# Mixing and band products of self-attention in four column tiles of 32, with the features in another order

**Profile.** The page is one execution under the profiler, slowest core; times in us unless marked ns, Lnnn a source line. Parts: engine busy times, 40 slices in busy tenths (PEclk is TensorE's granted clock), DMA queues, the critical chain, the costliest instruction groups (busy, mean ns, idle before and its releaser), DMA issues.

```text
span 852.9 us, 20803 instructions
## 1 busy us (share of the span) xinstructions
PE 805.5 (94%) x6837; PEld 605.5 (71%) x6837; DVE 654.1 (77%) x2466; ACT 609.7 (71%) x1595; POOL 427.7 (50%) x459
## 2 busy tenths in 40 slices
PE   9998999999999988999999999999999999999996
PEld 8876776766667766677777767667766777677785
DVE  4987778888998766777777667673888888985667
ACT  4547887888784367877877777774899999985341
POOL 2255667666644155254552534224665666425763
PEclk9999999999999999999999999999999999999999
DMA  9401761112103368977868688756122211100001
GB/s 321 157 25 45 224 194 51 55 60 81 70 15 124 124 216 269 295 218 242 277 205 268 215 247 255 239 177 212 42 66 67 66 66 66 64 2 1 26 25 50
DMA packets 105392, 115.64 MB, mean 136 GB/s; under 512 B 28589, under 2 KB 93869, under 8 KB 105030
## 3 DMA queue, kind: packets, MB, share of 16 engines
q1 hardware_dynamic: 104724, 113.97, 41.8%
q10 hardware_dynamic: 562, 0.35, 0.1%
HBM read 48.70 MB, written 51.82 MB: 118 GB/s over the span
## 4 chain that ended last, share of the span: by engine, by line
PE 46%; ACT 9%; DVE 5%; issue 3%; DMA 2%; POOL 1%; SPq 0%; DVEq 0%; ACTq 0%; POOLq 0%
PE bank L1544 7%; PE bank L242 6%; PE bank L250 4%; PE bank L2259 4%; PE bank L1559 3%; PE bank L2245 3%; ACT bias_area L2597 2%; PE bank L2276 2%; PE bank L1528 2%; PE bank L1585 2%; PE bank L1595 2%; PE bank L2309 2%; PE bank L2353 2%; PE bank L2347 2%; ACT Sx L1750 2%
## 5 line engine op out<-in xcount | busy, mean ns | idle before, releaser
L242 PE MATMUL bank<-x_feat,w_all_mats 128*128 128x256 f32 x384 | 92.7, 386 | 1.8 <-ACT q_full L358 0.6
L2994 POOL TENSOR_TENSOR bnd<-bnd,consts 128x60 f32<-128x60 f32 x64 | 18.1, 305 | 142.0 <-DMA bnd<-band_scratch 142.0
L242 PEld LDWEIGHTS bank<-x_feat,w_all_mats 128*128 128x128 f32 x384 | 70.5, 191 | 14.3 <-ACT rw L2639 3.8
L2597 ACT ACTIVATE bias_area<-bias_area,mq_two 128x256 f32<-128x256 f32 x128 | 66.2, 529 | 0.0
L1003 DVE COPY q_heads<-bank 128x512 f32<-128x512 f32 x64 | 42.0, 684 | 24.4 <-PE bank L717 24.4
L2773 DVE COPY q_heads<-bank 128x512 f32<-128x512 f32 x64 | 41.2, 683 | 23.2 <-PE bank L2259 23.2
L896 ACT ACTIVATE Sx<-Sx,mq 128x256 f32<-128x256 f32 x128 | 54.4, 498 | 5.4 <-DVE mq L995 5.4
L1750 ACT ACTIVATE Sx<-Sx,mq 128x256 f32<-128x256 f32 x128 | 54.3, 500 | 3.4 <-DVE mq L1848 3.4
L904 ACT ACTIVATE q_heads<-bank 128x512 f32<-128x512 f32 x64 | 37.8, 590 | 26.3 <-PE bank L717 26.3
L1856 DVE COPY q_heads<-bank 128x512 f32<-128x512 f32 x64 | 42.0, 684 | 17.0 <-PE bank L1544 17.0
L896 ACT ACTIVATE Pr<-Pr,mq 128x256 f32<-128x256 f32 x128 | 54.4, 502 | 0.9 <-DVE mq L995 0.9
(11 more groups left out here) (309 smaller groups left out, 2384.8 us busy)
## 6 DMA issues: line engine op xcount, KB each, us to landing
dist<-skew_scratch SPq DMA_DIRECT2D x64, 296.0 KB, 4.1
skew_scratch<-rw SPq DMA_DIRECT2D x30, 588.0 KB, 4.5
bnd<-band_scratch SPq DMA_DIRECT2D x64, 108.0 KB, 2.6
band_scratch<-bias_area SPq DMA_DIRECT2D x32, 162.0 KB, 2.5
band_scratch<-bias_area SPq DMA_DIRECT2D x32, 148.0 KB, 2.1
skew_scratch<-dist SPq DMA_DIRECT2D x4, 1024.0 KB, 7.1
context_values<-dist SPq DMA_DIRECT2D x8, 512.0 KB, 2.6
v_two<-context_values SPq DMA_DIRECT2D x8, 512.0 KB, 4.3
```

The lines of the kernel that those rows point to most:

```text
L242: last = pe.matmul(dst[:, m * S:(m + 1) * S], w[:, k, m * P:(m + 1) * P], rhs[:, k, :], start=(k == 0), stop=(k == FT - 1))
L2597: last = act.activation(rows_of(n, g)[:, t, :], rows_of(n, g)[:, t, :], ACT.Exp, bias=mq_two[:, n % 2, g, t:t + 1], scale=-1.0, accum_out= ...
```

**Old kernel.**

| | before |
|---|---|
| time, median of 3 runs | 854.84 us (854.80 to 855.61) |
| span of the profiled execution | 852.9 us (no time of its own is listed beside the three) |
| mean granted TensorE clock | 0.996 of full speed |
| TensorE products busy | 805.5 us (94%) |
| TensorE weight loads busy | 605.5 us (71%) |
| VectorE busy | 654.1 us (77%) |
| ScalarE busy | 609.7 us (71%) |
| GpSimd busy | 427.7 us (50%) |

**Reference program.**

```python
q, k, v = (proj(W, b) for W, b in ((Wq, bq), (Wk, bk), (Wv, bv)))     # (B, H, S, 16)
idx = jnp.clip(pos[None, :] - pos[:, None], -20, 20) + 20
attn1 = jnp.einsum('bhqd,bhkd->bhqk', q, k)
attn2 = jnp.einsum('bhqd,qkd->bhqk', q, rel_k[idx])
attn = jax.nn.softmax((attn1 + attn2) / scale, axis=-1)
w1 = jnp.einsum('bhqk,bhkd->bhqd', attn, v)
w2 = jnp.einsum('bhqk,qkd->bhqd', attn, rel_v[idx])
out = (w1 + w2).transpose(0, 2, 1, 3).reshape(B, S, E) @ Wo.T + bo
```

**Modification.**

`mix_heads` makes, for each half, four products with `mix` and four with `rel_mix`, each 32 wide and into its own column tile; `mix` shrinks from 256 to 64 columns and `rel_mix` from 512 to 32. The two pairs of heads of a tile lie side by side in it, and the rows of `Wo` and the entries of the value bias are put into the new order on the host. The second half goes to the second half of `o_bank` for every batch element but the last, and its mixing moves from the middle of the third round to behind that round's `weigh`. Its `scale` moves from between the first two `peaks` of VectorE's fourth round to behind all four. `turn_bands` of the second round's heads waits for `normed`.

```diff
@@ -263,11 +263,11 @@
             .rearrange("p t (e s v) -> p t e s v", e=H // 2, v=2)
         rel_all = sb("rel_all", [P, NREL])
         rel_blocks = sb("rel_blocks", [P, TT, H // FT * NB])
-        mix_parts = rw[:, 0, :, :, :].rearrange("p e w v -> p (e w v)")[:, 0:4 * P].rearrange("p (i n) -> p i n", i=2)
-        rel_parts = rw[0:2 * NBAND, 1, :, :, :].rearrange("p e w v -> p (e w v)")[:, 0:8 * P]\
+        mix_parts = rw[:, 0, :, :, :].rearrange("p e w v -> p (e w v)")[:, 0:P].rearrange("p (i n) -> p i n", i=2)
+        rel_parts = rw[0:2 * NBAND, 1, :, :, :].rearrange("p e w v -> p (e w v)")[:, 0:2 * VW]\
             .rearrange("p (i n) -> p i n", i=2)
-        mix = sb("mix", [P, 2 * P])
-        rel_mix = xn[0:2 * NBAND, :, :].rearrange("p t f -> p (t f)")
+        mix = sb("mix", [P, 2 * VW])
+        rel_mix = xn[0:2 * NBAND, 0, 0:VW]
         den = sb("den", [P, 2, TT, H])
         rl_wide = sb("rl_wide", [P, TT, D])
         consts = sb("consts", [P, S + 2 * TT * NPART + TT * NSTEP])
@@ -1291,7 +1291,7 @@
                         pool.tensor_tensor(mix[:, :], mix_parts[:, 0, :], mix_parts[:, 1, :], ALU.subtract)
                         pool.wait_ge(gx_mm, B)
                         pool.wait_ge(g_kept, B)
-                        pool.tensor_tensor(rel_mix[:, :], rel_parts[:, 0, :], rel_parts[:, 1, :], ALU.subtract)
+                        pool.tensor_tensor(rel_mix, rel_parts[:, 0, :], rel_parts[:, 1, :], ALU.subtract)
 
                     def relative_blocks():
 
@@ -2204,6 +2204,14 @@
 
                 return HP * (j // 2) + 2 * g + j % 2
 
+            def place(j, g):
+
+                return NQ * j + g
+
+            def mixed(b, m):
+
+                return o_bank[:, S:2 * S] if m == 1 and b < B - 1 else m_bank[:, 0:S]
+
             def pair_rows(n, u):
 
                 if n % 2 == 1:
@@ -2284,6 +2292,8 @@
                         j = n % NQ
                         pe.wait_ge(b_masked, n + 1)
                         pe.wait_ge(ot_sb, n + 1)
+                        if j == 1:
+                            ge(pe, normed, FT * (n // NQ))
                         for e in range(2):
                             for t in range(TT):
                                 i = TT * e + t
@@ -2344,15 +2354,17 @@
                         pe.wait_ge(ot_sb, NQ * b + 2 * (m + 1))
                         pe.wait_ge(bt_sb, NQ * b + 2 * (m + 1))
                         for e in range(2):
-                            pe.matmul(m_bank[:, 0:S], mix[:, e * P:(e + 1) * P], OTr[:, 2 * m + e, :],
-                                      start=(e == 0), stop=False)
+                            for u in range(2):
+                                r = VW * (2 * e + u)
+                                pe.matmul(mixed(b, m)[r:r + VW, :], mix[:, VW * u:VW * (u + 1)], OTr[:, 2 * m + e, :],
+                                          start=True, stop=False)
                         for e in range(2):
                             j = 2 * m + e
                             for u in range(2):
-                                c = (2 * e + u) * P + P // 2 * u
-                                last = pe.matmul(m_bank[P // 2 * u:P // 2 * (u + 1), 0:S], rel_mix[:, c:c + P // 2],
+                                r = VW * (2 * e + u)
+                                last = pe.matmul(mixed(b, m)[r:r + VW, :], rel_mix,
                                                  bT[0:2 * NBAND, 4 * j + TT * u:4 * j + TT * (u + 1), :],
-                                                 start=False, stop=(e == 1))
+                                                 start=False, stop=True)
                         last.then_inc(u_mm, 1)
 
                     def first_round(b, n):
@@ -2439,20 +2451,11 @@
                             scores(n + 1)
                             turn(n, 0)
                             turn(n, 1)
-                        if 1 <= b <= B:
-                            if b < B - 1:
-                                pe.wait_ge(r_sb, 4 * (b + 1) + 3)
-                            else:
-                                pe.wait_ge(normed, FT * (b - 1) + 1)
-                            mix_heads(b - 1, 1)
                         if b < B:
                             turn_bands(n - 2)
                             turn(n, 2)
                         if b < B - 1:
-                            if b >= 1:
-                                pe.wait_ge(normed, FT * b)
-                            else:
-                                pe.wait_ge(r_sb, 4 + 3)
+                            pe.wait_ge(r_sb, 4 * (b + 1) + 3)
                             rel_scores(b + 1, 3)
                         if b < B:
                             turn(n, 3)
@@ -2461,13 +2464,15 @@
                             project_q(b + 2)
                         if b < B:
                             weigh(n - 1)
+                        if b >= 1:
+                            mix_heads(b - 1, 1)
                         if b >= 2:
                             if b < B - 2:
                                 pe.wait_ge(q_sb, b + 3)
                             elif b == B - 2:
                                 pe.wait_ge(r_sb, 4 * B)
-                            elif b <= B:
-                                pe.wait_ge(normed, FT * b)
+                            else:
+                                pe.wait_ge(normed, FT * (b - 1) + 1)
                             pe.wait_ge(kept, b - 1)
                             transpose_tiles(pe, m_bank, x_tok[:, b - 2, :, :], xt_mm)
 
@@ -2591,7 +2596,7 @@
                 def _(act):
                     def exps(n, g):
 
-                        b, h = n // NQ, head(n % NQ, g)
+                        b, h = n // NQ, place(n % NQ, g)
                         for t in range(TT):
                             act.wait_ge(s_max, TT * (4 * n + g) + t + 1)
                             last = act.activation(rows_of(n, g)[:, t, :], rows_of(n, g)[:, t, :], ACT.Exp,
@@ -2809,7 +2814,7 @@
                     def scale(b, m):
 
                         dve.wait_ge(u_mm, FT * b + m + 1)
-                        dve.tensor_tensor(aT[:, m, :], m_bank[:, 0:S], rT[:, m, :], ALU.mult).then_inc(normed, 1)
+                        dve.tensor_tensor(aT[:, m, :], mixed(b, m), rT[:, m, :], ALU.mult).then_inc(normed, 1)
 
                     def clip(f):
 
@@ -2917,8 +2922,6 @@
                             peaks(n, 0)
                             if j == 1 and b < B - 1:
                                 copy_v(b)
-                            if j == 3 and b >= 1:
-                                scale(b - 1, 1)
                             peaks(n, 1)
                             if j == 1 and 2 <= b < B - 1:
                                 norm_begin(dve, y_steps, b - 2, y_mm, b - 1, m_bank, True, parts=(2,))
@@ -2937,8 +2940,8 @@
                                 norm_begin(dve, y_steps, b - 2, y_mm, b - 1, m_bank, True, parts=(1, 2))
                             if j == 1 and b < B - 1:
                                 copy_k(b + 1)
-                            if j == 2 and b >= 1:
-                                scale(b - 1, 0)
+                            if j >= 2 and b >= 1:
+                                scale(b - 1, j - 2)
                             if n >= 2:
                                 select_ot(n - 2)
                             if j == 3 and b == B - 1:
@@ -3235,6 +3238,9 @@
         for short, long in (("x0", "L0_xattn"), ("x1", "L1_xattn")):
             mats[f"{short}_W{c}"] = mats[f"{short}_W{c}"][:, paired]
             col[f"{short}_b{c}0"], col[f"{short}_b{c}1"] = halves(np.asarray(w[f"{long}_b{c}"])[paired])
+    mixed = np.arange(D).reshape(FT, 4, 2, DH).transpose(0, 2, 1, 3).reshape(-1)
+    mats["sa_Wo"] = mats["sa_Wo"][mixed]
+    col["sa_bv0"], col["sa_bv1"] = halves(np.asarray(w["L1_attn_bv"])[mixed])
     col["bz0"], col["bz1"] = halves(w["L0_attn_bz"].reshape(-1))
     col["bh0"], col["bh1"] = halves(w["L0_attn_bh"].reshape(-1))
     col["bg0"], col["bg1"] = halves(w["L0_attn_bg"])
@@ -3245,21 +3251,17 @@
         col[f"pair{i}"] = (np.arange(P) % 2 == i).astype(np.float32)
     rel_k, rel_v = w["L1_attn_rel_k"], w["L1_attn_rel_v"]
     col["rel_v_last"] = np.tile(rel_v[-1], P // DH)
-    mix = np.zeros((2, P, 2 * P), np.float32)
-    for e in range(2):
-        for g in range(4):
-            o, c = VW * g, e * P + VW * g + DH * e
-            for d in range(DH):
-                mix[0, o + d, c + d] = 1
-            mix[0, o + DH + 1:o + DH + 1 + NSTEP, c:c + DH] = rel_v[0]
-            mix[1, o + DH + 1:o + DH + 1 + NSTEP, c:c + DH] = rel_v[-1]
+    mix = np.zeros((2, P, 2 * VW), np.float32)
+    for g in range(4):
+        o, c = VW * g, DH * g
+        mix[0, o:o + DH, c:c + DH] = np.eye(DH)
+        mix[0, o + DH + 1:o + DH + 1 + NSTEP, c:c + DH] = rel_v[0]
+        mix[1, o + DH + 1:o + DH + 1 + NSTEP, c:c + DH] = rel_v[-1]
     rows_v = np.concatenate([np.repeat(rel_v[:1], NPART, 0), rel_v[1:NB]])
```

(10 more changed lines are left out.)

**After the run.** New time over old: 0.9829, so faster.

| | before | changed |
|---|---|---|
| time, median | 854.82 us (853.31 to 855.61, 4 runs) | 840.23 us (838.83 to 841.38, 4 runs) |
| ratio, 95% interval | | 0.9829 (0.9814 to 0.9845) |
| the profiled execution's own time and span | span 852.9 us | 838.83 us, span 837.0 us |
| TensorE products busy | 805.5 us | 788.8 us |
| rest of the span | 47.4 us | 48.2 us |

The change takes off 14.6 us, 1.7%. TensorE's busy time fell by 16.7 us, and the time in which it stood grew by 0.8 us. The trace writes each 32-bit product as two records, so the 64 new ones are four more for each of 16 mixings: 8 products where there were 6.

A forecast was written before the change was run, and what follows sets the result against it. The prediction took TensorE as the bound: 14.1 us from the mixings and about 1 us from a vanished wait make 15.1 us, less a tenth 13.6 us, so 841.2 us, range 838 to 846 us.

The forecast's parts named there:

- TensorE is the bound, and a microsecond off its list is nearly one of time: In self-attention TensorE is busy 39.80 and 39.75 of 40.00 us, so a microsecond off its list is nearly one of time.
- Eight products in four tiles cost what the value products cost, 1.00 us: In each half's mixing, eight 32-wide products laid out in four column tiles like the value products take 1.00 us.
- A mixing gives back 0.88 us, 14.1 us in all: Each half's mixing falls from 1.88 to 1.00 us; 16 of them, two halves in eight batch elements, give 14.1 us.
- TensorE's wait for VectorE's scaling goes in part, about 1 us: The second half leaves the projections' shared bank, ending its product's wait for scaling: about 1 us of 2.5 us in six waits.
- The new wait of the band transposes costs next to nothing: Band transposes now wait for the scaling, costing at most the scaling itself, since they already waited for the selection behind it.
- the strongest way to a slower kernel: Second half's scaling, behind four peak operations, reaches band transposes 2.2 us late per batch element: 17.6 us, 857.3 us; slower 0.02.
- A tenth is lost because TensorE will meet ScalarE's exponentials or copies late: A tenth of the 15.1 us is taken off, as TensorE running ahead sometimes meets ScalarE late, leaving 13.6 us.

**Why the prediction was right.**

**The main cause.** Nearly the whole gain comes from making the mixing of one half of the heads as eight 32-wide products that lie in four column tiles, which TensorE works at the same time: two turns of four products, side by side within a turn, where there were four turns of wider ones. One mixing takes 0.89 to 0.98 us of TensorE's time where it took 1.98 us, start to start, and TensorE was the bound: busy 39.80 and 39.75 of 40 us in two stretches of self-attention. With the narrow products alone, in the old bank and the old order, the kernel took 841.50 us, 12.8 us less than the kernel before in that session. With the bank and the order alone it took 855.80 us, a ratio of 1.0016 (0.9999 to 1.0034), so those give nothing by themselves. Beside the narrow products the new place saves TensorE another 1.9 us of busy time (790.7 to 788.8 us), which the time does not show clear of the noise. With all eight narrow products in one tile a mixing took 3.55 us and the kernel 875.63 us, slower than the kernel before. The changed kernel took 840.23 us, a ratio of 0.9829 (0.9814 to 0.9845).

**Predicted: 841.2 us, range 838 to 846 us, faster. Measured: 840.23 us.** The terms, one by one:

- *TensorE is the bound, and a microsecond off its list is nearly one of time.* It held. TensorE's busy time fell by 16.7 us and the span by 15.9 us (852.9 to 837.0).
- *Eight products in four tiles cost what the value products cost, 1.00 us.* It held: 0.89 us and 0.98 us. The Trainium skill, "TensorEngine Tiling (Array Packing)", "Theoretical Speedup", states up to four times for a dimension of at most 32; here one tile against four measured 3.55 against 0.98 us, 3.6 times.
- *A mixing gives back 0.88 us, 14.1 us in all.* The mechanism was right, and the size too small: the busy time fell by 16.7 us, 1.04 us for each of 16 mixings. Start to start a mixing became 1.00 us shorter in the second half and 1.09 us in the first. The 0.88 us compared pieces of the chain that ended last, which begin only where the record before them ends, so the old mixing counted as 1.88 us instead of 1.98 us; 0.98 us for each would have been 15.7 us. The rest is in the neighbours, which the forecast left alone. A group of products takes about 0.1 us more where the next group is of another width: 32-wide products 0.89 us ahead of 32-wide ones and 0.98 us ahead of 128-wide ones, 128-wide transposes 1.01 us ahead of 128-wide products and 1.11 us ahead of 32-wide ones.
- *TensorE's wait for VectorE's scaling goes in part, about 1 us.* This step failed. That wait belonged to the first half, which stays in the shared bank: with only the second half moved, and wide products, it is still 2.5 us in six places. The shorter mixing left VectorE about 1 us less before the relative scores, and the wait grew to 5.1 us in as many places; it is 5.1 us with the narrow products alone too. VectorE has its own work ahead of the scaling, so the scaling, which had started 0.11 us behind the start of the value products, now starts 0.99 us behind it. VectorE is busy for the whole of the 4.25 us around such a place (457.75 to 462.00 us; so is ScalarE, but the wait is for the scaling), and for that short stretch VectorE sets the pace. With the first half moved behind its value products as well the wait vanished and the kernel took 836.60 us, though the interval, 0.9768 to 0.9823, still overlaps the changed kernel's.
- *The new wait of the band transposes costs next to nothing.* It held: no such wait is in the trace. Bank and order alone moved the median by 1.5 us, with an interval from nothing to 2.9 us, so the 17.6 us that the forecast named as the strongest way to a slower kernel, from late scalings in front of these transposes, did not come.
- *A tenth is lost because TensorE will meet ScalarE's exponentials or copies late.* A loss there was, for another reason. From 16.7 us of work taken away 15.9 us came out of the span of the profiled executions, a loss of 0.8 us. The waits of the weight loads for self-attention's exponentials stayed about as they were, 4.1 us before and 4.3 us after (300 to 610 us), while those for the scaling doubled. The medians differ by 14.6 us; the profiled execution of the changed kernel was the fastest of its four runs, so the rest of the gap may be spread between runs. The nearness of 841.2 to 840.23 us is therefore partly luck, from errors of opposite sign: a saving too small by 2.6 us, and a wait taken as 1 us shorter that grew.

**What to carry to other kernels.**

Where TensorE is full and a product has many zero columns in its weights, it can be packed into narrow products, one in each column tile. That pays by the turns saved, here two of four and 1.0 us of 1.98 us for each group. It pays only if the products are spread over the tiles; their order in the list did not matter here. Put groups of the same width next to each other: a passage to another width cost about 0.1 us here. Read the price start to start in the timeline, and ask of every shortened stretch which engine had been using it to get its own work done: its wait, hidden until then, is where the next part of the gain goes.

**What the runs showed of the hardware.**

TensorE did not start products in the order of its list once they lay in different column tiles. With mixing and band products alternating in the list and in the compiled program, tile by tile, the trace has all mixing products start first and all band products 0.43 us later, and the kernel took 838.61 us, no longer than with the order by rounds. With all eight products of a mixing in one tile, three records of value products started 0.21 us before the last record ahead of them in the list (474.18 against 474.39 us), presumably in the three free tiles. The Trainium skill, "TensorE: Matmul & The Clock Gate", "The mechanism", states that matmuls start in the order of the program. These records differ from it, and the measurement decides; the ends of products are modelled in the profile, so nothing is said here about the order in which they end. That each tile goes through its own products is a reading of these starts; no run tests it apart. I had expected the alternating order to cost 16 to 24 us, because I took the list's order for the order of starting.
